# Layer 3 in four quarters on four groups of columns, and a new place for a group of transposes

**Profiler page.** The page is one execution under the profiler, slowest core; times in us unless marked ns, Lnnn a source line. Parts: engine busy times, 40 slices in busy tenths (PEclk is TensorE's granted clock), DMA queues, the critical chain, the costliest instruction groups (busy, mean ns, idle before and its releaser), DMA issues.

```text
span 381.0 us, 13767 instructions
## 1 busy us (share of the span) xinstructions
PE 342.3 (90%) x6302; PEld 314.5 (83%) x6302; DVE 257.6 (68%) x256; ACT 111.7 (29%) x191; POOL 265.0 (70%) x280
## 2 busy tenths in 40 slices
PE   0556988799999999999999999998899999999896
PEld 0546877699979989898889988897889988898795
DVE  4797939997559938692769925991659927761431
ACT  2325246123223231423223230334023240422212
POOL 6878777777777777777777777777777777775000
PEclk9997789999999999999999999999899999999999
DMA  7999953242433324332523234222433324212000
GB/s 161 253 245 242 230 137 91 73 110 56 120 86 82 78 58 120 85 79 55 126 80 86 76 73 136 64 70 58 118 86 77 82 59 119 59 49 52 4 3 1
DMA packets 18080, 36.55 MB, mean 96 GB/s; under 512 B 5638, under 2 KB 7310, under 8 KB 18022
## 3 DMA queue, kind: packets, MB, share of 16 engines
q0 software_dynamic: 8704, 17.84, 19.3%
q1 hardware_dynamic: 9302, 17.82, 18.0%
q10 hardware_dynamic: 16, 0.01, 0.0%
HBM read 35.64 MB, written 0.01 MB: 94 GB/s over the span
## 4 chain that ended last, share of the span: by engine, by line
PE 55%; POOL 17%; DMA 9%; issue 8%; DVE 7%; ACT 3%; SPq 1%; DVEq 0%; ACTq 0%
POOL rows L356 17%; PE vec_ps L381 13%; PE vec_ps L383 12%; PE gram_ps L413 8%; DMA table_raw<-tbl 6%; PE h_ps L429 5%; PE vec_ps L398 5%; PE h_ps L430 4%; PE h_ps L431 4%; DVE select L756 4%; DMA rows<-tbl,index 2%; PE h_ps L492 1%; DMA ids<-ids_matrix 1%; ACT vecs L620 1%; PE h_ps L487 1%
## 5 line engine op out<-in xcount | busy, mean ns | idle before, releaser
L356 POOL DMA_INDIRECT rows<-tbl,index x272 | 264.1, 971 | 84.1 <-issue 81.4
L756 DVE TENSOR_TENSOR select<-ids,row_ps 125x1024 fp32r<-125x1024 int32 (+1 forms) x144 | 178.5, 1303 | 4.6 <-DMA ids<-ids_matrix 4.1
L381 PE MATMUL vec_ps<-select,table_hi 125*128 125x256 f32 x624 | 162.1, 298 | 21.2 <-DVE table_lo L744 13.3
L383 PE MATMUL vec_ps<-select,table_lo 125*128 125x256 f32 x624 | 157.1, 289 | 1.2 <-issue 1.2
L381 PEld LDWEIGHTS vec_ps<-select,table_hi 125*128 125x128 f32 x624 | 122.5, 196 | 28.0 <-issue 22.2
L383 PEld LDWEIGHTS vec_ps<-select,table_lo 125*128 125x128 f32 x624 | 123.4, 198 | 1.4 <-issue 1.4
L620 ACT COPY vecs<-vec_ps 128x512 f32<-128x512 f32 x36 | 29.2, 811 | 101.0 <-PE vec_ps L383 101.0
L413 PEld LDWEIGHTS gram_ps<-vecs 128*27 128x27 f32 x4096 | 45.0, 105 | 16.7 <-issue 6.3
L413 PE MATMUL gram_ps<-vecs 128*27 128x27 f32 x4096 | 54.3, 194 | 4.8 <-issue 1.7
L775 DVE SCALAR_TENSOR_TENSOR h_lo<-h_ps,h_hi 128x512 fp32r<-128x512 f32 x15 | 10.4, 692 | 53.4 <-ACT h_hi L645 53.4
L398 PE MATMUL vec_ps<-ident,rows 128*128 128x128 f32 x272 | 39.6, 280 | 7.6 <-DMA rows<-tbl,index 3.0
(11 more groups left out here) (63 smaller groups left out, 276.6 us busy)
## 6 DMA issues: line engine op xcount, KB each, us to landing
ids<-ids_matrix SPq DMA_DIRECT2D x36, 240.0 KB
rows<-tbl,index POOLq DMA_INDIRECT x272, 2.6
table_raw<-tbl SPq DMA_DIRECT2D x6, 480.0 KB
table_raw<-tbl SPq DMA_DIRECT2D x4, 600.0 KB
dense_t<-dense_by_dim SPq DMA_DIRECT2D x8, 128.0 KB, 2.5
w1p<-w_pairs SPq DMA_DIRECT2D x1, 672.0 KB
ids<-ids_matrix SPq DMA_DIRECT2D x36, 10.0 KB
w2s<-w SPq DMA_DIRECT2D x1, 512.0 KB
```

The costliest lines, as they stand in the source:

```text
L356: nc.gpsimd.indirect_dma_start(out=rows[r][:, v * D:(v + 1) * D], out_offset=None, in_=gather_tables[v][:, :], in_offset=bass.IndirectOffs ...
L381: nc.tensor.matmul(half, table_hi[m][:, c, :], chosen, start=c == 0 and i == 0, stop=False, skip_group_check=True)
L383: last = nc.tensor.matmul(half, table_lo[m][:, c, :], chosen, start=False, stop=c == STEPS[group] - 1, skip_group_check=True)
L756: nc.vector.tensor_tensor(select[:, k % SELECT_RING, 0:half, :], ids[slot][:, i:i + 1, :].broadcast_to([KV, half, UB]), numbers, ALU.is_eq ...
```

**Timings so far.**

| | before |
|---|---|
| median of 3 runs, us | 382.93 (382.55 to 384.13) |
| the profiled execution's own time, us | 382.83 |
| its span, us | 381.0 |
| TensorE matmul busy, us (share) | 342.3 (90%) |
| VectorE busy, us (share) | 257.6 (68%) |
| GpSimd busy, us (share) | 265.0 (70%) |
| ScalarE busy, us (share) | 111.7 (29%) |
| granted TensorE clock, mean | 0.978 |
| GpSimd in the gathers of L356: 272 x | 264.1 busy, 84.1 idle before them |

**Task.**

```python
e = jnp.stack([tbl_0[ids[:, 0]], ..., tbl_25[ids[:, 25]]], axis=1)      # 2048 x 26 x 128
all_vecs = jnp.concatenate([dense_proj[:, None, :], e], axis=1)         # 2048 x 27 x 128
interactions = jnp.einsum('bnd,bmd->bnm', all_vecs, all_vecs)
z = jnp.concatenate([dense_proj, interactions[:, rows, cols]], axis=1)  # upper triangle, 351 pairs
h = jnp.concatenate([z, dense_proj], axis=1)                            # 607
h = jnp.maximum(h @ W_top1 + b_top1, 0.0)                               # 512
h = jnp.maximum(h @ W_top2 + b_top2, 0.0)                               # 256
y = h @ W_top3                                                          # 2048 x 1
```

**Change tried.**

`layer3` multiplied the two halves of the hidden layer (128 rows each) with one column of weights, 256 samples at once, into row 0 of the result. It now does so for four quarters of 64 samples: quarter q goes to the group of columns that begins at 32q and so to partition 32q, and the copy and the store read four partitions of 64 numbers. That is eight matmuls in place of two. Apart from that, in every turn the third group of transposes of the first tile moves ahead of look-up group 3 and so right behind the second group; layer 1 of the turn before keeps its place behind the two.

```diff
--- before.py
+++ after.py
@@ -154,7 +154,9 @@
         h1_hi = sb("h1_hi", [P, C1, UB], fp32r)
         h1_lo = sb("h1_lo", [P, C1, UB], fp32r)
         h2_t = sb("h2_t", [P, C2, UB])
-        y_row = h2_t[0:1, 0, :]
+
+        Y = UB // NQ
+        y_quarters = h2_t[:, 0, 0:Y]
         ident = sb("ident", [P, P])
 
         w1p_hi = sb("w1p_hi", [K1, NC, H1], fp32r)
@@ -219,12 +221,16 @@
 
 
 
+        def looked_up_after(turn, k):
+
+            return {0: [2], 2: [3, *looked_up_in(turn)[4:]]}.get(k, [])
+
         USERS = [("M", 0, 0)]
         for turn in range(TURNS):
             n = len(groups_in(turn))
             USERS += [("M", turn, 1)] + [("X", turn, -1)] * (turn > 0)
             for k in range(n):
-                USERS += [("T", turn, k)] + [("M", turn, 2 + k)] * (2 + k in looked_up_in(turn))
+                USERS += [("T", turn, k)] + [("M", turn, g) for g in looked_up_after(turn, k)]
             if turn < TURNS - 1:
                 USERS += [("T", turn, k) for k in range(n, 2 * n)] + [("M", turn + 1, 0), ("X", turn, 0)]
             else:
@@ -277,7 +283,7 @@
 
         block = ctx.enter_context(nc.Block())
 
-        y_rows = y.rearrange("(t b) o -> t o b", b=UB)
+        y_rows = y.rearrange("(t q b) o -> t q (o b)", q=NQ, b=Y)
         TILE = [slice(u * P, (u + 1) * P) for u in range(U)]
 
 
@@ -489,8 +495,9 @@
             def layer3(turn):
                 pe.wait_ge(h2_kept, (turn + 1) * C2)
                 for c in range(C2):
-                    last = nc.tensor.matmul(h2_ps[0:1, 0, :], w3s[:, c:c + 1], h2_t[:, c, :], start=c == 0,
-                                            stop=c == C2 - 1)
+                    for q in range(NQ):
+                        last = nc.tensor.matmul(h2_ps[q * Q:q * Q + 1, 0, 0:Y], w3s[:, c:c + 1],
+                                                h2_t[:, c, q * Y:(q + 1) * Y], start=c == 0, stop=c == C2 - 1)
                 last.then_inc(y_made, 1)
 
             def look_ups(turn):
@@ -500,12 +507,10 @@
                     tile_pairs(turn, -1)
                 for k in range(len(groups_in(turn))):
                     transpose_group(turn, k)
-                    if turn > 0 and k == 2:
-                        layer1(turn - 1, 0)
-                    if 2 + k in looked_up_in(turn) and k < 2:
-                        look_up(turn, 2 + k)
-                    if k == 2 and MG - 1 in looked_up_in(turn):
-                        look_up(turn, MG - 1)
+                    for group in looked_up_after(turn, k):
+                        look_up(turn, group)
+                        if group == 3 and turn > 0:
+                            layer1(turn - 1, 0)
 
 
 
@@ -654,9 +659,9 @@
 
             def give_y(turn):
                 act.wait_ge(y_made, turn + 1)
-                nc.scalar.copy(y_row, h2_ps[0:1, 0, :]).then_inc(y_kept, 1)
+                nc.scalar.copy(y_quarters, h2_ps[:, 0, 0:Y]).then_inc(y_kept, 1)
                 act.wait_ge(y_kept, turn + 1)
-                act.dma_start(y_rows[turn, :, :], y_row).then_inc(y_out, 16)
+                act.dma_start(y_rows[turn, :, :], h2_t[0:P:Q, 0, 0:Y]).then_inc(y_out, 16)
 
             def keep_look_ups(turn):
                 keep_looked_up(turn, 1)
@@ -664,12 +669,10 @@
                     keep_pairs(turn, -1)
                 for k in range(len(groups_in(turn))):
                     keep_group(turn, k)
-                    if turn > 0 and k == 2:
-                        relu1(turn - 1, 0)
-                    if 2 + k in looked_up_in(turn) and k < 2:
-                        keep_looked_up(turn, 2 + k)
-                    if k == 2 and MG - 1 in looked_up_in(turn):
-                        keep_looked_up(turn, MG - 1)
+                    for group in looked_up_after(turn, k):
+                        keep_looked_up(turn, group)
+                        if group == 3 and turn > 0:
+                            relu1(turn - 1, 0)
 
             for m in range(6):
                 raise_table(m)
```

**Estimate beforehand.** GpSimd's gathers set the pace until TensorE's wait at 267.9 us, TensorE afterwards. Savings of 2.2 (layer 3), 0.1 (copy) and 0.3 us (transposes) make 2.6 us, 382.9 to 380.3 us; predicted 380.4 us, between 378.9 and 382.3 us.

**Effect.** New time over old: 1.0049, so close to no change.

| | before | changed |
|---|---|---|
| median of 20 runs each, us | 381.99 (377.74 to 387.03) | 383.50 (380.94 to 384.82) |
| ratio, 95% interval | | 1.0049 (1.0026 to 1.0071) |
| the profiled execution's own time, us | 382.83 | 384.82 |
| its span, us | 381.0 | 382.9 |
| TensorE instructions (matmul records) | 6302 | 6398 |

The change is 0.4% (medians) to 0.5% (ratio) slower, not 0.7% faster. A ratio leaves out every execution more than 1.5% above the fastest of its kernel, 5 of the 20 of the kernel before here and 14 of the 35 in the first four experiments, and as those of the 35 ran at the same granted clock as the others, the medians of all runs are given beside each ratio. Runs of either kernel scatter by several us, and the profiled run of the changed kernel is the slowest of its 20. So the traces are read for what happens where, the medians for how much.

The account below looks back on a forecast made before the run.

Parts of the forecast that it names:

- the sum: After 268 us: layer 3 2.2 us, last copy 0.1 us, merged transposes 0.3 us; 2.6 us saved in all.
- The saving in layer 3: Each layer 3: sixteen passes of 64 columns in 0.45 us instead of 1.02 us for four records, 0.55 us saved.
- four of these savings count in full: The four layer 3s left after 268 us, at 281.5, 326.3, 357 and 378 us, save 2.2 us together.
- TensorE runs almost without a gap after the gather of 268 us: TensorE waits 2.70 us for a gather at 267.9 us; savings from there to the end count in full.
- each merged pair of transposes gives back 0.1 to 0.2 us: Eight transposes in a run take 1.09 us against twice 0.60 us; two such pairs after 268 us give 0.3 us.
- what is saved before 268 us only lengthens the wait for a gather: GpSimd's gathers land regardless of TensorE, so earlier savings lengthen the 2.70 us wait, by some 1.5 us.
- the clock is the strongest way to a slower kernel: After the longer gather wait, slow passes last 3 us more and quarters save only 1 us: 384.9 us; slower 0.05.

Follow-up runs that it names:

- the first four experiments: Quarters alone 380.76 us and moved transposes alone 384.12 us; six padding matmuls before layer 3 in the old kernel 384.37 us; changed kernel less six gram matmuls a turn 380.61 us.

**Why the prediction was wrong.**

**The main cause** has two parts of about the same size, and the sum had the first not at all and the second with the wrong sign.

The first is TensorE running out of instructions in the gram of the last tile. Its instructions are fetched in blocks of 256. Layer 3 in quarters brings 24 more instructions a turn (12 passes and their weight loads). By the last turn the program has shifted by 168, and the edges of two blocks fall into pieces of the gram, which use up 128 instructions in 0.74 us. The waits there were 1.70 and 0.97 us in the changed kernel's trace, and none in the trace before. The changed kernel began that gram 0.9 us ahead of the kernel before (359.02 against 359.89 us) and ended 1.9 us behind it: from the start of that gram to the end it took 23.9 us against 21.1 us. With 22 one-column matmuls added in the last turn, which make the shift a whole block, that stretch fell to 21.6 us, and the median from 383.50 to 381.34 us, 2.2 us less with 88 instructions more (ratio to the kernel before 0.9972, interval 0.9947 to 0.9997, instead of 1.0049, 1.0026 to 1.0071). This part is shown, and it is larger than the loss of 1.5 us.

The second is the moved transposes. The kernel with the quarters but the old order took 380.76 us, 2.7 us less than the changed one; the kernel with the new order but the old layer 3 took 384.12 us, 1.9 us more than the kernel before it was timed against (382.22 us; ratio 1.0040, 1.0002 to 1.0078). That the new order costs time is shown as well, though that interval begins close to 1. Without either part the change would have been a gain by the medians, and the runs do not say which of the two is the larger.

**The saving in layer 3, forecast at 0.55 us each.** Right, even low: 16 passes took 0.33 us to the next matmul against 0.95 us, 0.62 us saved. The Trainium skill, "TensorE: Matmul & The Clock Gate", section "Measured speedup vs the span model", has 2.38 times for three tiles of columns; here four gave 0.95 / 0.33 = 2.9.

**That four of these savings count in full, 2.2 us.** Wrong for two. The prediction held that TensorE runs almost without a gap after the gather of 268 us; in the trace of the kernel before it still waited five times for over 0.2 us, 4.3 us in all. The layer 3 ahead of the gram of the last tile is followed by one of them, a wait for VectorE's transpose of the gram before; it grew from 1.15 to 1.77 us, by just what layer 3 gave (2.18 us from layer 3 to the gram in both). At the end, layer 3 gave 0.60 us and the copy 0.14 us, but what follows the store's issue, 1.48 us before, took 1.98 us with four rows: 0.24 us are left. So two at 0.62 us and one at 0.24 us, 1.5 us.

**That each merged pair of transposes gives back 0.1 to 0.2 us.** Wrong in sign. The sum took the duration of a lone group (0.60 us) for its cost; to the next matmul it is 0.36 us. From the start of eight in a run to the look-up behind them it is 1.05 us, of which TensorE waits 0.24 us for ScalarE to empty the bank, which nobody had to wait for when another look-up stood between. That is 1.05 against 0.72 us, less 0.08 us at layer 1: 0.25 us lost a turn, 0.5 us in the two turns that the sum counted and 2 us in all eight. The moved transposes alone lost 1.9 us by the medians, so most of the eight turns may have counted; that is an estimate, as the waits at edges in that trace are longer too.

**That what is saved before 268 us only lengthens the wait for a gather.** The changed kernel did not come early enough to wait there. It reached those transposes at 267.98 us instead of 264.15 us, after waits at edges of 0.84 and 1.23 us in turns 3 and 4 and 1.3 us in turn 2. The gathers' pace did hide losses instead of gains: 3.8 us later at this point, but only 0.8 us later at the layer 3 of that turn (282.34 against 281.52 us), since the wait of 2.70 us and the slow passes behind it were gone. With most loads of ids left out the changed kernel came early, waited 1.03 and 1.25 us for gathers around 265 us, and took 382.0 us. So that part of the reasoning holds where TensorE is early, and not where it has been made late.

**That the clock is the strongest way to a slower kernel.** Not in the changed kernel's trace, where the clock is at its upper level (2.4 GHz) from 40 us to the end of the work. With the quarters alone it fell to 0.57 for 353 to 358 us after a wait of 1.77 us, so it can be a further cost of reaching that wait early; how often it falls in the changed kernel is open.

**The sum with these terms**, for one trace of each kernel: 1.5 - 0.5 = 1.0 us to the good. The waits at edges of over 0.4 us after 268 us are 3.6 us in the changed trace (0.93, 1.70, 0.97) against 0.95 us before: 2.7 us to the bad. Together 1.7 us slower; the spans differ by 1.9 us, the medians by 1.5 us. So two steps failed: the sum priced instructions by their passes and had no term for where they push the rest of the program (2.7 us here), and it put the merged transposes at 0.3 us gained where they lost 0.5 us.

**What stays open.** Why waits at edges come with the moved transposes alone, although no edge moves, is argued, not isolated. The late fetches there began when a burst of loads of ids had ended (321.5 us with a burst that ended at 321.6 us, 151.1 us behind 150.9 us), and leaving the loads out removed such waits from the changed kernel; but the order was not run without loads. The waits of the last tile have no such burst near them, and no run shows why the first of the two fetches there began as late as 3.2 us into the block ahead. Nor is it shown why the quarters alone are faster by the medians with a last tile as long as the changed kernel's: their trace reached that tile 7.0 us before the kernel before did, but 2.8 us of that were there at the first layer 3 already (109.4 against 112.2 us), where the change had hardly begun.

**What to carry to other kernels.**

Count the instructions of a change on an engine that runs dense with small ones, weight loads included. Here an idle "issue" in the middle of a run of equal matmuls, right behind a fetch of the instruction queue, was the engine out of program, and a wait of 0.95 us of that kind stood in the trace before the change. Moving the edge of a block from a dense piece to a wait was worth 2.2 us here, as much as the whole saving that was forecast for layer 3. For an instruction's cost read the step to the next instruction, not its duration, and follow every saving to the next wait before it is counted. When a change has two parts, time each alone: here one gained and the other lost.

**What the runs showed of the hardware.**

- TensorE's instructions come in packets of 16,384 bytes, 256 instructions each. A packet took 0.88 to 1.9 us, the first instruction of it ran no sooner than 1.20 us after its end, and fetches started at least 3.28 us apart.
- A fetch can start late. Behind the start-up it began up to 231 instructions into the block ahead, right after a burst of loads of ids (434 packets in 4 to 5 us) on the same core's DMA engines; with these loads left out it was at most 140 in that part.
- Sixteen fp32 passes of 64 columns on four groups of columns took 0.33 us, four of 256 columns on one group 0.95 us.
- The store of 1 KB from four partitions took 0.5 us longer at the end of the kernel than from one: 1.97 to 1.99 us from its issue to the end of the span in the five traces that have it, against 1.48 to 1.49 us in the other three.
- Adding 88 instructions made a kernel of 383.5 us about 2.2 us faster.
